# Larger statistics batches, a longer ring and a different share of halved banks in a normalise, 2-D DCT and add kernel

## The diff under test

A batch of statistics has 16 groups (the first nine batches have 4, 4, and seven times 8 groups, 64 groups in all), so there are 37 chains where there were 65, each over rows twice as wide. The ring has 40 slots for 32. From group 24 to 52, at every fourth step, VectorE makes the statistics of two groups instead of one, so that it is 23 groups ahead after that instead of 15. In a batch of 16 the groups 3, 5, ..., 15 have their first bank in f16, 7 of 16 where it was 3 of 8; that makes 211 halved banks where there were 183. The final wait counts stores for a ring that does not divide 512.

```diff
-BATCH = 8
-RING = 32
+BATCH = 16
+RING = 40
...
-FIRST_BATCHES = (BATCH // 2, BATCH // 2)
+FIRST_BATCHES = (4, 4, 8, 8, 8, 8, 8, 8, 8)
...
-STATS_AHEAD = CHAIN_AHEAD + BATCH
+STATS_AHEAD = CHAIN_AHEAD + 8
+MORE_AHEAD = range(24, 56, 4)
 SINGLE_LOADS = 4
-HALVED_PLACES = (3, 5, 7)
+HALVED_PLACES = (3, 5, 7, 9, 11, 13, 15)
...
-                sp.wait_ge(stored[s], (groups // RING + (2 if s == RING // PAIR - 1 else 0)) * 16)
+                sp.wait_ge(stored[s], ((groups - s * PAIR + RING - 1) // RING + (2 if s == (groups - 1) % RING // PAIR else 0)) * 16)
...
+            def stats_at(g):
+                if g in FIRST_STATS:
+                    return FIRST_STATS[g]
+                first = g + STATS_AHEAD + sum(1 for more in MORE_AHEAD if more < g)
+                return first, first + (2 if g in MORE_AHEAD else 1)
+
             def step(g):
...
-                for ahead in range(*FIRST_STATS.get(g, (g + STATS_AHEAD, g + STATS_AHEAD + 1))):
+                for ahead in range(*stats_at(g)):
                     if inside(ahead):
                         group_stats(ahead)
```

More of the change, by code:

```diff
@@ L94, in build @@
     groups = x.shape[0] * x.shape[1] // IMAGES
-    assert groups % RING == 0
     sizes = [*FIRST_BATCHES, *[BATCH] * ((groups - sum(FIRST_BATCHES)) // BATCH)]
```

## What the kernel has to compute

```python
def reference(x):
    # dct: (128, 128) matrix, f32
    g = x.reshape(16, 32, 8, 128, 128)
    m = mean(g, axis=(2, 3, 4)); s = var(g, axis=(2, 3, 4))
    n = ((g - m) / sqrt(s + 1e-5)).reshape(x.shape)
    y = einsum('bchw,vw->bchv', n, dct)
    return x + einsum('bchv,kh->bckv', y, dct)
```

## Where the time went without the edit

| quantity | value |
|---|---|
| time, median of 3 runs | 1631.58 us (1631.5 to 1631.62) |
| time of the profiled execution | 1633.55 us |
| span of the profile | 1631.8 us |
| mean granted TensorE clock | 0.998 |
| TensorE (PE) busy | 1600.8 us, 98% |
| VectorE (DVE) busy | 1564.5 us, 96% |
| GpSimd (POOL) busy | 1341.3 us, 82% |
| ScalarE (ACT) busy | 1309.0 us, 80% |
| moved by DMA | 540.43 MB, mean 331 GB/s over the span |

### One profiled run, no edit

One profiled execution on the slowest core, in us unless ns is written; L12 is line 12 of the kernel. 1 busy time (PEld: TensorE's weight loads), 2 busy tenths in 40 slices (PEclk: granted clock), 3 DMA queues, 4 the chain that ended last, 5 costly groups with the idle time before them and its releaser, 6 DMA issues.

```text
span 1631.8 us, 54234 instructions
## 1 busy us (share of the span) xinstructions
PE 1600.8 (98%) x21342; PEld 1592.0 (98%) x21342; DVE 1564.5 (96%) x2827; ACT 1309.0 (80%) x2297; POOL 1341.3 (82%) x1549
## 2 busy tenths in 40 slices
PE   6899999999999999999999999999999999999998
PEld 5799999999999999999999999999999999999997
DVE  6899999999999999999999999999999999999995
ACT  4588888888888888888888878888888888888886
POOL 3688888888888888888888888888888888888886
PEclk9999999999999999999999999999999999999999
DMA  9999999999999999999999999999999999999966
GB/s 275 350 351 332 336 337 347 334 337 332 343 339 352 335 340 337 343 341 346 336 339 340 339 352 331 335 348 344 333 335 344 343 340 340 340 335 341 346 197 182
DMA packets 667084, 540.43 MB, mean 331 GB/s; under 512 B 8272, under 2 KB 536784, under 8 KB 666832
## 3 DMA queue, kind: packets, MB, share of 16 engines
q10 hardware_dynamic: 528416, 268.45, 56.2%
q1 hardware_dynamic: 138416, 268.52, 49.1%
HBM read 268.50 MB, written 268.44 MB: 329 GB/s over the span
## 4 chain that ended last, share of the span: by engine, by line
PE 95%; DVE 2%; DMA 0%; issue 0%; ACT 0%; POOL 0%; SPq 0%; DVEq 0%; POOLq 0%; ACTq 0%
PE t_ps L509 47%; PE y_ps L522 14%; PE y_ps L524 14%; PE y_ps L525 14%; PE t_ps L505 3%; PE t_ps L506 3%; PE t_ps L504 3%; DVE part_stats L245 1%; DVE x_ring L334 1%; DMA x_ring<-x_dram 0%; PE chain_ps L535 0%; ACT th L386 0%; ACT t_sb L386 0%; POOL tl L447 0%; SPq L223 0%
## 5 line engine op out<-in xcount | busy, mean ns | idle before, releaser
L447 POOL TENSOR_TENSOR tl<-t_sb,th 128x1024 f16<-128x1024 f32 x512 | 1093.8, 2136 | 232.2 <-ACT t_sb L386 126.7
L509 PE MATMUL t_ps<-dct,x_ring 128*128 128x128 f32 x6728 | 869.8, 280 | 10.9 <-DMA x_ring<-x_dram 6.0
L509 PEld LDWEIGHTS t_ps<-dct,x_ring 128*128 128x128 f32 x6728 | 798.2, 193 | 11.8 <-issue 5.9
L386 ACT ACTIVATE th<-t_ps,inverse 128x512 f16<-128x512 f32 x841 | 582.3, 692 | 168.5 <-PE t_ps L509 146.5
L522 PE MATMUL y_ps<-dh,th 128*128 128x128 f16 x4096 | 712.3, 219 | 2.2 <-POOL tl L447 1.1
L525 PE MATMUL y_ps<-dh,tl 128*128 128x128 f16 x4096 | 712.5, 219 | 0.0
L524 PE MATMUL y_ps<-dl,th 128*128 128x128 f16 x4096 | 712.4, 219 | 0.0
L334 DVE SCALAR_TENSOR_TENSOR x_ring<-y_ps,undo,x_ring 128x1024 f32<-128x1024 f32 x513 | 651.1, 1269 | 12.1 <-PE y_ps L525 11.9
L245 DVE BATCH_NORM_STATS2 part_stats<-x_ring 128x6 f32<-128x512 f32 x1024 | 651.6, 677 | 4.3 <-DMA x_ring<-x_dram 4.3
L386 ACT ACTIVATE t_sb<-t_ps,inverse 128x512 f32<-128x512 f32 x841 | 585.3, 696 | 0.0
L522 PEld LDWEIGHTS y_ps<-dh,th 128*128 128x128 f16 x4096 | 401.5, 98 | 4.4 <-issue 1.7
(11 more groups left out here) (35 smaller groups left out, 577.7 us busy)
## 6 DMA issues: line engine op xcount, KB each, us to landing
out_dram<-x_ring ACTq DMA_DIRECT2D x255, 1024.0 KB, 10.5
x_ring<-x_dram SPq DMA_DIRECT2D x254, 0.5 KB, 9.7
x_ring<-x_dram SPq DMA_DIRECT2D x4, 512.0 KB, 6.6
out_dram<-x_ring ACTq DMA_DIRECT2D x1, 512.0 KB, 5.7
out_dram<-x_ring ACTq DMA_DIRECT2D x2, 256.0 KB, 5.1
dct<-dct_dram SPq DMA_DIRECT2D x1, 64.0 KB, 1.8
```

The lines of the kernel that those rows point to most:

```text
L386: last = nc.scalar.activation(into, t, ACT.Identity, scale=gain)
L447: nc.gpsimd.tensor_tensor(tl[:, g % SPLIT_RING, :], t_sb[:, g % T_RING, :], th[:, g % SPLIT_RING, :], ALU.subtract).then_inc(tl_done, 1)
L509: last = nc.tensor.matmul(into, x_ring[:, s, i * P:(i + 1) * P], dct[:, :], start=first, stop=True, skip_group_check=True)
```

## A guess before measuring

VectorE was taken to bound the steady stretch at 3.10 us a group, with TensorE and DMA close behind; 38 us gained, less 9.5 us for early statistics, less little, gave 1604 us, range 1586 to 1628 us.

## On the chip

Run time stayed within half a per cent, up by 0.43%.

The changed kernel takes 1638.68 us (median of 6 runs, 1637.92 to 1641.89); the kernel before takes 1631.60 us (6 runs, 1631.1 to 1632.54). The ratio is 1.0043, with a 95% interval of 1.0033 to 1.0053: 7.1 us slower. The profiled execution of the changed kernel took 1641.89 us with a span of 1640.1 us; that of before took 1633.55 us with a span of 1631.8 us.

What follows compares the result with a forecast made beforehand.

Steps and rivals of the forecast that it cites:

- the 38 us forecast: Steady stretch: 3.01 to 3.02 us a group expected instead of 3.10, 448 x 0.085 = 38 us gained.
- VectorE sets the steady pace, since its residual never waits: Steady stretch, 258 groups: residual never waits for TensorE (idle 0.0), so VectorE's work makes the 3.10 us a group.
- the prediction's estimate of TensorE's pace: Steady stretch, changed kernel: TensorE's own pace put at 2.95 to 3.02 us a group.
- the 55 us that were to come off VectorE: VectorE's work: 28 chains removed (90 us), less 28 wider chains (11 us) and 28 added low halves (24 us).
- TensorE's f16 banks save 0.25 us each, 7 us in all: TensorE's 28 added f16 banks: some 670 ns each against 912 ns for an f32 bank, 7 us in all.
- Eight statistics brought forward cost 9.5 us: Groups 24 to 52, VectorE full: eight statistics moved from the run's end, where TensorE then binds longer; 9.5 us lost.
- The longer ring: Ring's first fill: no cost forecast; DMA counted only as a pace limit, 2.98 us a group at 352 GB/s.
- The prediction's own case for a slower kernel: Whole run: TensorE's pace already 3.09 us, only its 7 us gained, early statistics cost 9.5 us or more; slower 0.09.

## Review

### Why the prediction was wrong

**The main cause.** The kernel got 7.1 us slower because its start lost some 17 us, and the steady gain was only 8.5 us, not the 38 us forecast. Of the loss 10.2 us lie at groups 12 to 24: a ring of 40 slots loads 8 groups (4.2 MB) more before any load has to wait for a store; meanwhile ScalarE, which issues the stores in order with its own work, was held up in issues of 6.02 and 7.28 us, and TensorE ran dry behind it for 6.5 us in three pieces. Behind the longest, of 3.31 us, its granted clock was 0.50 from 114 to 120 us, which cost some 2.9 us more. With the ring of 40 put alone into the kernel before, it took 1640.94 us against 1632.33 us, 8.6 us more (6 to 11). With the first loads of the changed kernel held to 32 groups ahead it took 1633.22 us, not to be told from the kernel before. Another 7.2 us lie at groups 24 to 56, where eight statistics were brought forward; with the low halves before group 64 left out 2.3 us were left of it, and the chain of waits there, 65% VectorE's statistics, residuals and low halves in the changed kernel, was all TensorE's.

**"VectorE sets the steady pace, since its residual never waits": this step failed, and with it the sum.** The pace is TensorE's. The timeline of TensorE in the kernel before, which the prediction did not use, shows it:

```profile
600.39 0.22 PE L504 MATMUL t_ps<-dh,xh 128*128 128x128 f16 x1
600.44 0.22 PE L505 MATMUL t_ps<-dl,xh 128*128 128x128 f16 x1
...
601.06 1.11 PE L509 MATMUL t_ps<-dct,x_ring 128*128 128x128 f32 x8
602.00 0.22 PE L522 MATMUL y_ps<-dh,th 128*128 128x128 f16 x1
...
603.35 2.00 PE L509 MATMUL t_ps<-dct,x_ring 128*128 128x128 f32 x16
605.18 0.22 PE L522 MATMUL y_ps<-dh,th 128*128 128x128 f16 x1
```

F16 matmuls start 56 ns apart, from one phase to the next without a gap: 0.67 us for the halved bank (600.39 to 601.06), 0.94 us for the f32 bank, 1.35 us for stage 2, 1.83 us for two f32 banks. A group without a halved bank is then 3.18 us and one with it 2.96 us; five of the one and three of the other make 3.10 us a group, the measured pace with no stall left over. With 7 halved groups of 16 the same sum is 3.08 us, and 3.09 was measured; the prediction's estimate of TensorE's pace, 2.95 to 3.02 us, was too low. The prediction took a group's 3.10 us as VectorE's, and supposed that TensorE lost time out of sight inside the modelled ends of its matmuls. It didn't. An experiment shows it: with two halved banks in eight instead of three, the kernel before took 1645.81 us against 1632.33 us, 13.5 us more, though VectorE had 61 low halves less; TensorE's 61 slower banks are an estimated 15 us. The Trainium skill, page Trainium Kernel Development and Optimization, section Performance Expectations, calls the matmuls' busy time a bad measure of how close a kernel is to its roofline (the most that the hardware could give), and the busy share of weight loads (with the share of the peak arithmetic rate that is reached) a good one. The trace agrees: weight loads were busy for 796.74 us of 800 in the kernel before.

**Why the missing wait misled.** VectorE can be ahead without an idle row, because the waiting sits inside a record. Its low halves read two operands from SBUF. Where one began during GpSimd's subtraction it ended 0.55 us after that did (175 of 176 in the changed kernel) and took up to 1.89 us; where none was running it took 0.74 to 0.78 us. Over the steady stretch their mean was 920 ns before, 1156 ns after the change and 1313 ns with two halved banks in eight: the more room VectorE has, the longer they get. The Trainium skill, page SBUF — State Buffer, section SBUF: two separate sides, says that a VectorE instruction with two SBUF inputs and a GpSimd instruction that reads SBUF take a shared port in turn, whole instructions at a time; the ends of these records agree with it. So the 55 us that were to come off VectorE did not show: its busy time over the whole run is 1569.1 us, where it was 1564.5, and its low halves take 246.8 us instead of 174.3.

**"TensorE's f16 banks save 0.25 us each, 7 us in all": right.** From group 64 to 508 the changed kernel gains 8.5 us; from 128 to 480 it is 16.3 ns a group, and 0.25 us x 1/16 is 15.6 ns. This was all that the change had to give TensorE, and the prediction named it only as the small term.

**"Eight statistics brought forward cost 9.5 us": right in kind, a little high.** 7.2 us were lost at groups 24 to 56, 8.9 us where the first loads were held back. VectorE is full there: before the change it has 2.38 us of residual and statistics, 0.40 us of chain and 3/8 of 0.74 us of low half at the least, 3.06 us a group against TensorE's 3.10, so that hardly any of eight times 1.19 us can be hidden.

**The longer ring: no term at all.** The prediction saw the DMA as a limit on the pace (352 GB/s), not that the ring's first fill is 4.2 MB more at a time when loads and stores already compete. The prediction's own case for a slower kernel, 1635 us, had TensorE's pace and the early statistics right and so came nearest; the fill was missing in it too.

**What stays open.** The three parts do not add up one by one: with both the loads held back and the early low halves left out the kernel took 1633.31 us against 1632.05 us, not the 1625 to 1629 us of the sum, and 4.2 us were lost between groups 40 and 48. By the trace the put-off loads then held up stores, in issues of 5.62 and 5.33 us; that was not tried by itself. With the ring of 40 filled over some 200 groups in the kernel before, half of its loss was still there (1635.97 us against 1632.01 us). Why the issue of a store takes up to 7.28 us when loads are many was read from the trace, not tried with stores on another queue. The 2.9 us put down to TensorE's clock were read from the trace too; with the ring of 40 alone, where TensorE was idle for at most 2.00 us at a time, the clock stayed at 1.00 and 3.1 us less were lost at groups 12 to 24.

### What to carry to other kernels

An engine that shows no idle time need not set the pace: add up start-to-start distances for each engine over one period, and look for a kind of instruction whose duration varies at one shape, since its slack can be hidden there. A deeper ring is not free where loads and stores already crowd the DMA: its first fill is a burst, and an engine that issues stores in order with its own work stands still behind it. When work is moved forward in time, check that the engine has room in the very groups that it is moved to.

### What the runs showed of the hardware that was not expected

The issue of a store on ScalarE's queue, 0.38 us as a rule, takes as long as 7.28 us while loads are many, at 365 GB/s of both together from 80 to 120 us, and ScalarE does none of its later work meanwhile. In the steady stretch, at 342 GB/s, 1.05 MB of loads let go at once were followed by an issue of 4.24 us. A low half of one shape took 0.74 us with no subtraction of GpSimd's running when it began and up to 1.89 us otherwise, and ended 0.55 us after the subtraction in 175 of 176 cases; GpSimd's tiny additions took about 0.65 us instead of 0.20 us in the 176 cases in which a low half was under way when they began.
